# The last tile's layer 1 in two halves of 64 samples, one of them ahead of the last unit's turn

### What does this kernel compute?

```python
e = jnp.stack([tbl_0[ids[:, 0]], ..., tbl_25[ids[:, 25]]], axis=1)      # 512 x 26 x 128
combined = concatenate([dense[:, None, :], e], axis=1)                  # 512 x 27 x 128
interactions = einsum('bfd,bgd->bfg', combined, combined)[:, iu, ju]    # 351 pairs
h = concatenate([dense, interactions, dense], axis=1)                   # 512 x 607
h = maximum(h @ W_top1 + b_top1, 0)                                     # 512 x 512
h = maximum(h @ W_top2 + b_top2, 0)                                     # 512 x 256
y = h @ W_top3                                                          # 512 x 1
```

### Which lines change?

The last tile's layer 1 is computed for its first 64 samples (block 6) and its last 64 (units 7 and 8) apart. The first halves of parts 0 to 2 stand ahead of the last unit's turn, that of part 3 behind it, all ahead of the last unit's products; the second halves stand where the whole was. The sums lie in the upper halves of the two banks of `gram_ps`, which the units leave free. Parts 0 and 1 of tile 2 both stand ahead of unit 7's products. VectorE folds block 6 before it copies unit 7's products.

```diff
-        spare = gram_ps[:, 1, quads // 2:quads // 2 + 2, :].rearrange("p q c -> p (q c)")
-        last_layer1_at = [layer1_ps[:, 0:P], turn_ps[:, 0, 0:P], turn_ps[:, 1, 0:P], spare]
+
+        last_layer1_at = [gram_ps[:, b, q:q + 2, :].rearrange("p q c -> p (q c)") for b, q in ((0, quads // 2), (1, quads // 2), (0, quads // 2 + 2), (1, quads // 2 + 2))]
...
                 pairs_of_dve(6)
+                fold(6)
                 pairs_of_dve(7)
-                fold(6)
                 fold(7)
...
+                def last_layer1(m, half):
+                    t, some = tiles - 1, slice(half * BLOCK, (half + 1) * BLOCK)
+                    pe.wait_ge(folded, pieces_through(t * P + (half + 1) * BLOCK))
+                    if m >= 2 and half == 1:
+
+                        pe.wait_ge(layer1_out, t * n1 + m - 1)
+                    for i in range(PAIR_PARTS):
+                        last = nc.tensor.matmul(last_layer1_at[m][:, some], w_pairs_sb[:, i, m * P:(m + 1) * P], pairs[:, t % 2, 0, i, some],
+                                                start=(i == 0), stop=(i == PAIR_PARTS - 1))
+                    if half == 1:
+                        last.then_inc(layer1_done, 1)
...
-                layer1(2, (0,))
+                layer1(2, (0, 1))
                 products(7)
-                layer1(2, (1, 2))
+                layer1(2, (2, 3))
+                for m in range(n1 - 1):
+                    last_layer1(m, 0)
                 turn_last_pass()
-                layer1(2, (3,))
+                last_layer1(n1 - 1, 0)
                 products(8)
                 layer2(2)
                 for m in range(n1):
-                    layer1_pairs(tiles - 1, m, last_layer1_at)
+                    last_layer1(m, 1)
```

### What did one profiled run look like?

How to read it: one execution, slowest core, us unless ns; L and a number is a source line. 1 busy time by engine, 2 the same in 40 slices (tenths; PEclk the granted TensorE clock), 3 DMA queues, 4 the chain that set the end, 5 groups by cost and what they waited for, 6 DMA issues and landing times.

```text
span 136.2 us, 2523 instructions
## 1 busy us (share of the span) xinstructions
PE 107.3 (79%) x927; PEld 84.3 (62%) x927; DVE 77.3 (57%) x181; ACT 62.2 (46%) x168; POOL 63.3 (46%) x70
## 2 busy tenths in 40 slices
PE   5976998343037699999999953596899999999992
PEld 2463685111024378888887751595799998898880
DVE  4589995200070679999994510275691806887401
ACT  3589640000340398958602420264665547558220
POOL 8778787877873187757873787108000000000000
PEclk9999999955555559999999999559999999999999
DMA  4999979971235018951232221001000000000000
GB/s 98 300 356 347 312 219 344 358 275 58 58 88 162 0 48 277 276 200 48 72 93 64 61 58 52 25 5 39 24 0 24 1 6 21 2 0 5 0 0 1
DMA packets 8972, 14.90 MB, mean 109 GB/s; under 512 B 2340, under 2 KB 3904, under 8 KB 8832
## 3 DMA queue, kind: packets, MB, share of 16 engines
q1 hardware_dynamic: 6896, 10.68, 23.7%
q0 software_dynamic: 1920, 3.94, 10.1%
q10 hardware_dynamic: 144, 0.13, 0.3%
HBM read 14.47 MB, written 0.00 MB: 106 GB/s over the span
## 4 chain that ended last, share of the span: by engine, by line
PE 71%; issue 17%; ACT 3%; DMA 2%; DVE 2%; another core or an unknown queue 1%; SPq 1%; DVEq 0%; ACTq 0%
PE gram_ps L694 18%; PE gram_ps L696 17%; PE gram_ps L639 14%; PE layer_ps L647 8%; PE turn_ps L606 6%; PE layer_ps L668 6%; DMA table_sb<-in_hot_tables 2%; DVE one_hot L519 1%; PE turn_ps L647 1%; ACT table_hi L398 1%; ACT hidden_t L456 1%; ACT pairs L443 1%; PE gram_ps L647 1%; DVE table_lo L508 0%
## 5 line engine op out<-in xcount | busy, mean ns | idle before, releaser
L372 POOL DMA_INDIRECT rows<-in_gathered_tables,row_at x60 | 60.4, 1007 | 31.4 <-issue 16.9
L694 PE MATMUL gram_ps<-one_hot,table_hi 128*128 128x512 f32 x94 | 41.8, 445 | 13.3 <-issue 11.2
L696 PE MATMUL gram_ps<-one_hot,table_lo 128*128 128x512 f32 x94 | 39.5, 421 | 1.1 <-issue 1.0
L519 DVE TENSOR_SCALAR one_hot<-hot_ids_sb,row_ids 128x1024 fp32r<-128x1024 int16 (+1 forms) x52 | 35.2, 711 | 8.3 <-PE gram_ps L696 6.7
L694 PEld LDWEIGHTS gram_ps<-one_hot,table_hi 128*128 128x128 f32 x94 | 19.3, 205 | 24.1 <-issue 17.5
L548 DVE COPY pairs<-gram_ps 27x128 f32<-27x128 f32 (+3 forms) x76 | 19.7, 259 | 22.0 <-PE gram_ps L639 21.1
L639 PE MATMUL gram_ps<-features_t 128*59 128x54 f32 x512 | 20.4, 232 | 7.2 <-issue 7.0
L508 DVE TENSOR_TENSOR table_lo<-table_sb,layer_ps 128x512 fp32r<-128x512 f32 (+1 forms) x25 | 16.1, 644 | 15.9 <-issue 14.9
L639 PEld LDWEIGHTS gram_ps<-features_t 128*59 128x59 f32 x512 | 17.8, 146 | 10.3 <-issue 9.8
L383 ACT COPY features_t<-turn_ps 128x384 f32<-128x384 f32 x19 | 9.1, 490 | 31.4 <-issue 17.3
L443 ACT COPY pairs<-gram_ps 27x128 f32<-27x128 f32 (+3 forms) x68 | 15.8, 233 | 16.6 <-PE gram_ps L639 15.9
(11 more groups left out here) (42 smaller groups left out, 29.8 us busy)
## 6 DMA issues: line engine op xcount, KB each, us to landing
table_sb<-in_hot_tables SPq DMA_DIRECT2D x22, 256.0 KB
hot_ids_sb<-in_hot_ids SPq DMA_DIRECT2D x5, 256.0 KB
w_pairs_sb<-in_w_pairs SPq DMA_DIRECT2D x1, 1024.0 KB
rows<-in_gathered_tables,row_at POOLq DMA_INDIRECT x60, 2.5
w_dense_sb<-in_w_dense SPq DMA_DIRECT2D x1, 512.0 KB
w_sb<-in_w SPq DMA_DIRECT2D x1, 512.0 KB
table_sb<-in_hot_tables SPq DMA_DIRECT2D x3, 128.0 KB, 2.2
dense_sb<-in_dense_f SPq DMA_DIRECT2D x1, 256.0 KB
```

The lines of the kernel that those rows point to most:

```text
L372: pool.indirect_dma_start(rows[:, p % rows_ring, m, :], None, gathered_tables, bass.IndirectOffsetOnAxis(ap=row_at[:, t, at:at + 1], axis= ...
L519: nc.vector.tensor_scalar(one_hot_at(g, c)[:, 0:size, :], hot_ids_sb[:, g % ids_ring, 0:size, :], row_id(g, c), None, ALU.is_equal).then_i ...
L694: nc.tensor.matmul(hot_bank(g, t), piece_columns(table_hi, q, c), one_hot_at(g, c)[:, t, :], start=(c == 0), stop=False)
L696: last = nc.tensor.matmul(hot_bank(g, t), piece_columns(table_lo, q, c), one_hot_at(g, c)[:, t, :], start=False, stop=(c == GROUP_PARTS[g] ...
```

### How fast was the old version?

| | before |
|---|---|
| median of 3 runs | 137.48 us (136.47 to 137.74) |
| profiled execution | 137.71 us, its span 136.2 us |
| TensorE matmul busy | 107.3 us (79% of the span) |
| TensorE weight load busy | 84.3 us (62%) |
| VectorE busy | 77.3 us (57%) |
| ScalarE busy | 62.2 us (46%) |
| share of TensorE in the chain that ended last | 71% |
| granted TensorE clock, 118 to 130 us | 1.00 |

### What did the forecast say?

The prediction took TensorE to bound the stage: eight halves at about 0.84 us, 6.7 us, less 3.8 us replaced or filled, gave +2.9 us on the median before, so 140.4 us, range 138.3 to 141.3.

### What happened to the run time?

New time over old: 1.0324, so slower.

| | before | after |
|---|---|---|
| median of 10 runs | 137.21 us (136.47 to 139.47) | 141.67 us (140.56 to 142.47) |
| profiled execution | 137.71 us, span 136.2 us | 139.88 us, span 138.2 us |
| ratio | | 1.0324, 95% interval 1.0281 to 1.0368 |
| TensorE matmul busy, passes | 107.3 us, 927 | 108.6 us, 959 |
| TensorE weight load busy | 84.3 us | 88.6 us |

The kernel became slower, by 4.46 us between the medians. On a second chip the unaltered change took 142.07 us beside 139.31 us of the kernel before: ratio 1.0237, interval 1.0163 to 1.0311. The two intervals overlap. Medians here are of all timed executions, while the ratios leave out those more than 1.5% above the fastest of the same kernel, so the two disagree where times spread widely.

What follows compares the result with a forecast made beforehand.

Steps and rivals of the forecast that it cites:

- the mechanism: Split layer 1 of the last tile: a 128-column load can't hide behind 64 moving columns, so passes stay near 105 ns.
- the sign: Whole kernel: slower by over 1%, chance 0.77; within 1% 0.20; faster by over 1% 0.03.
- The bound: TensorE, up to the last unit's products: only 0.2 us idle to fill, so first halves push those products back.
- The cost of a half: One half of one 128-wide output of the last tile's layer 1: about 0.84 us, near 105 ns a pass.
- The gain behind the fold: Last tile's layer 1 behind the fold: four halves replace 3.58 us, taking 3.36 us.
- The sum: TensorE's stage: eight halves, 6.7 us, less 3.8 us for the replaced work and filled idle time, net +2.9 us.
- The way out: Layer 1 halves: loads stream faster than their lengths suggest, halves cost 0.45 us, kernel 137.3 us; chance of within 1% 0.20.
- The step that failed: From stage to whole kernel: the net of +2.9 us became a predicted 140.4 us, range 138.3 to 141.3.

### Why the prediction had the mechanism and the sign right, and missed the time

The main cause: in the split layer 1 each pass still loads 128 weight columns, the load takes as long as 128 moving columns do, and so passes of 64 columns follow one another at the same distance as passes of 128, 112 ns. The split turned 32 passes into 64 at the same price each, and the 32 added ones stand where TensorE had only 0.2 us to spare. Halving the weights to 64 columns in these passes brought the distance to 58 ns, and the kernel to 0.6% above the kernel before, where the change is 3.2% above it in one comparison and 2.4% in another; halving the moving columns to 32, or doubling them to 128, left it at 112 ns. With layer 1 whole again and all else of the change kept, the kernel took 139.21 us beside 138.92 us of the kernel before, so the loss belongs to the halves; with the first halves left out, 138.80 us, so half of that layer 1 alone was no faster than the whole, and the price lies in the passes in front.

- **The bound.** The forecast said that TensorE is full from unit 7's products on and that first halves push unit 8's products back. Right: the distance from unit 7's products to unit 8's went from 4.26 to 6.82 us with TensorE busy throughout; another 0.61 us (from 3.60 to 4.21 us) lies between block 6's and unit 7's products, where one more part of tile 2 was put.
- **The cost of a half.** A half (64 samples of one 128-wide part, eight passes) was put at 0.84 us, 105 ns a pass, from the lengths of weight loads of 59 and 128 columns. The 24 front passes took 2.62 us, which is 0.87 us for each of three; inside the group the distance is 112 ns. The Trainium skill, "TensorE: Matmul & The Clock Gate", section "LDWEIGHTS (loading the stationary operand)", gives a load's time as its columns over 1.2 in ns, whatever the rows: an estimate of 107 ns for 128 columns and 53 ns for 64. At the full granted clock the measured distances of 112 and 58 ns each lie 5 ns above it. At the lower granted clock (1.2 GHz) they don't agree: with 32 moving columns the passes then lay 213 to 217 ns apart, twice the estimate.
- **The gain behind the fold.** The forecast let the last tile's layer 1 behind the fold shrink from 3.58 to 3.36 us, by 0.2 us; it went from 3.84 to 3.79 us, and the distance from its start to layer 2 fell by 0.06 us. Slightly too much was given to it.
- **The sum.** Forecast +2.9 us; the stage from block 6's products to the last layer 2 went from 15.69 to 18.80 us, +3.11 us, and to 18.81 us in the other profile of the change.
- **The way out.** Cheap halves of 0.45 us, with 137.3 us, were named as the strongest way to the other side, with 59-column loads that follow one another every 35 ns as the hint. Such halves need passes of 56 ns. With 128 weight columns they followed at 112 ns, and the 58 ns of the passes with 64 weight columns are for half of the outputs. The 59-column loads follow even faster than was said, every 27 ns, but they fill two different halves by turns, and the loads of layer 1 did not behave like them.
- **The step that failed** is the last one, from the sum to the time of the kernel and its range: everything outside the stage was put at nothing, without a reason. The forecast added the stage's change to the median before, got 140.4 us, and let the range end at 141.3; the median came out at 141.67 us, 4.46 us more than before. Only 3.11 us of this are in the stage; some 1.3 us are outside it. In the second comparison the medians were 142.07 and 139.31 us, 2.76 us apart, which is even a little less than the stage grew. Two things outside the stage are seen to move. One is the time that an execution takes beyond its span, which runs from the first to the last instruction on the core. In the first comparison the ten timed executions of the change took 2.07 us there on average, three of them 2.75 to 3.02 us and the others 1.6 to 1.9; the kernel before took 1.51 us in its profiled execution, the only one of that comparison whose span is kept, and 1.50 to 1.60 us in all 32 executions beside the later runs. That is about 0.5 us of the 4.20 us between the means (141.50 and 137.30 us), by this estimate, and leaves some 0.6 us beside the stage's 3.11. The other is the stages ahead, in which no kernel was altered: block 6's products began between 114.49 and 117.41 us in eight profiles, with the granted clock at its lower level at different times between 8 and 101 us. A range for the change of a median needs this width, about 1 us on each side by these figures, beside the doubt about the mechanism; the top of the range left 0.9 us above the likeliest time while the sum itself ran 0.2 us low.
- **Left open.** Why the first comparison shows some 1.3 us more than the stage was not settled. The clock ahead of the stage is seen to vary and was not tied to the change. The time beyond the span goes with the first halves in front: it was 1.49 to 1.60 us in all 20 executions in which they were taken out or undone, but up to 3.0 us where they stood, with 2.59 and 2.90 us in two of ten executions with 64 weight columns, on the same chip as those 20. Why is not known; on the second chip the unaltered change took only 1.6 to 1.8 us there.

### What carries over to other kernels?

Splitting a matmul along its moving columns pays only while a pass moves more columns than its weight load takes: here, in fp32 with 128 weight columns, 128 moving columns were already the break-even. Passes of 32, 64 and 128 moving columns all followed at 112 ns, passes of 256 at 216 ns. Before work is moved ahead of a wait, look whether the engine has idle time there (0.2 us here for 3.5 us of passes), and count passes, not columns. Where the weight load bounds, fewer or narrower loads are the way left; one load for more samples would be such a way, and was not tried here. And when a forecast of a stage becomes one of a median, let the range also hold what lies outside the stage.

### What did the runs show of the hardware beyond that?

A weight load's length in the trace (192 ns for 128 columns, 138 ns for 64, 135 ns for 59) is not the distance between passes (112 and 58 ns). The difference of lengths per column tells more: 56/69 = 0.81 ns between 59 and 128 columns, and 128 times that is 104 ns. The distances themselves differ by (112 - 58)/64 = 0.84 ns a column. A group's time over its count mixes in its first and last pass: it gave 108 to 112 ns for passes that all follow at 112 ns, and 64 ns for passes that follow at 58.

The 59-column products of the pairs, which go by turns to the lower and the upper half of the output partitions, start in twos, a few ns apart within the two and some 57 ns from one two to the next: 32 loads take 0.99 us, (0.99 - 0.14)/31 = 27 ns each. So two of them take about as long as one pass with 64 weight columns that always went to the same half; whether the turns explain it was not tried.

The granted clock can fall to its lower level in the last microseconds while TensorE is busy. With the first halves left out, it fell at 132 us right behind 32 narrow passes in the profiled execution, and the eight layer 2 passes took 3.56 us of the chain instead of 1.94; with 32 moving columns it fell at 126.5 us among the last 8 of 32 such passes, and unit 8's products took 1.85 us instead of 1.12. The lower clock doubles a pass that its weight load bounds as well: the narrow passes went from 112 to some 214 ns, as layer 2's went from 216 to 427 ns. Both profiles of the change itself, with the same or more passes of 64 columns, kept a clock of 1.00 from 95 us to the end. What decides between the two was not found.
